# Expert tiles grouped by shared weights, with three weight buffers and an early part of the plan

**Profiler page.** One profiled execution on the slowest core, in us unless ns is written; L12 is line 12 of the kernel. 1 busy time (PEld: TensorE's weight loads), 2 busy tenths in 40 slices (PEclk: granted clock), 3 DMA queues, 4 the chain that ended last, 5 costly groups with the idle time before them and its releaser, 6 DMA issues.

```text
span 3401.1 us, 78002 instructions
## 1 busy us (share of the span) xinstructions
PE 2615.6 (77%) x33890; PEld 1936.5 (57%) x33890; DVE 1759.1 (52%) x3974; ACT 1202.0 (35%) x2396; POOL 609.8 (18%) x621
## 2 busy tenths in 40 slices
PE   3458878877896888788787969886687646779998
PEld 3244556456645655575466456555544546668887
DVE  4554766485658556765856585566439421111111
ACT  0322454255326333642553263335125412212221
POOL 0003300600060034006100600340010011102222
PEclk8667987888697979768986979797688768889999
DMA  2122201411130132013112301320110067667665
GB/s 78 32 64 57 51 2 55 103 20 45 49 77 9 45 76 57 2 46 100 33 45 50 76 9 45 75 51 2 57 63 2 7 206 235 207 232 213 199 202 152
DMA packets 230150, 266.00 MB, mean 78 GB/s; under 512 B 148064, under 2 KB 175600, under 8 KB 227440
## 3 DMA queue, kind: packets, MB, share of 16 engines
q1 hardware_dynamic: 214464, 234.79, 24.0%
q0 software_dynamic: 15344, 26.22, 3.2%
HBM read 211.41 MB, written 53.76 MB: 78 GB/s over the span
## 4 chain that ended last, share of the span: by engine, by line
PE 57%; DVE 19%; ACT 9%; DMA 7%; issue 5%; SPq 2%; POOL 0%; DVEq 0%; ACTq 0%
PE banks L1964 19%; DMA arena<-in_cols 6%; PE banks L2489 6%; PE banks L2508 4%; PE banks L2279 4%; PE banks L2196 3%; PE banks L2299 2%; PE banks L2304 2%; DVE hT L1530 2%; PE banks L2231 2%; PE banks L2066 1%; PE banks L2038 1%; PE banks L2107 1%; ACT arena L895 1%; ACT ring L895 1%
## 5 line engine op out<-in xcount | busy, mean ns | idle before, releaser
L2489 PE MATMUL banks<-arena 128*128 128x256 f32 (+1 forms) x1472 | 282.8, 357 | 88.3 <-DMA arena<-in_cols 88.2
L1873 POOL DMA_INDIRECT h_d<-h_tok,pos_now x64 | 66.0, 1031 | 1453.4 <-DVE pos_now L1715 1436.4
L2489 PEld LDWEIGHTS banks<-arena 128*128 128x128 f32 x1472 | 252.0, 213 | 120.0 <-DMA arena<-in_cols 98.0
L1082 ACT ACTIVATE arena<-banks,arena 128x256 f32<-128x256 f32 (+1 forms) x368 | 136.3, 421 | 520.3 <-PE banks L2489 520.3
L1964 PE MATMUL banks<-hT,ring 128*128 128x512 f32 x640 | 297.8, 622 | 7.8 <-DVE arena L1380 7.8
L2279 PE MATMUL banks<-arena 32*32 32x64 f32 (+2 forms) x6144 | 185.6, 294 | 144.5 <-ACT arena L906 64.5
L2279 PEld LDWEIGHTS banks<-arena 32*32 32x32 f32 (+2 forms) x6144 | 165.0, 175 | 182.2 <-issue 103.3
L2508 PE MATMUL banks<-arena 128*128 128x256 f32 x1136 | 252.6, 379 | 0.0
L2279 PE MATMUL banks<-arena,xn 32*32 32x64 f32 (+2 forms) x6144 | 166.3, 289 | 109.8 <-DVE xn L1538 58.6
L1964 PE MATMUL banks<-arena,ring 128*128 128x512 f32 x512 | 224.0, 595 | 6.2 <-ACT arena L852 6.2
L2508 PEld LDWEIGHTS banks<-arena 128*128 128x128 f32 x1136 | 212.4, 190 | 27.1
(11 more groups left out here) (364 smaller groups left out, 4827.6 us busy)
## 6 DMA issues: line engine op xcount, KB each, us to landing
arena<-in_w_ring SPq DMA_DIRECT2D x92, 1024.0 KB, 7.3
ring<-in_w_ring SPq DMA_DIRECT2D x104, 512.0 KB, 4.3
arena<-h_d SPq DMA_DIRECT2D x25, 516.0 KB, 4.0
n_d<-NA SPq DMA_DIRECT2D x8, 1024.0 KB, 3.9
arena<-n_d SPq DMA_DIRECT2D x16, 512.0 KB, 8.1
u_d<-arena SPq DMA_DIRECT2D x8, 1024.0 KB, 3.9
NA<-u_d SPq DMA_DIRECT2D x32, 256.0 KB, 5.6
arena<-in_b SPq DMA_DIRECT2D x46, 128.0 KB, 8.0
```

Of the source, the lines that this page charges most:

```text
L1082: ins_ = act.activation(hid1[:, i % 2, t, 0:SPAN[i] * P], bank[pair][:, half * T1:half * T1 + SPAN[i] * P], ACT.Gelu, bias=b1[:, i % 2, t: ...
L2489: i_ = mm(bank[t // 2][:, (t % 2) * T1:(t % 2) * T1 + n], w1[:, i % 2, t // 4, at_:at_ + P], h_cols[:, i % 2, k, 0:n], start=(k == 0), sto ...
```

**Timings so far.**

| what | us |
|---|---|
| median of 3 runs | 3398.45 |
| lowest and highest | 3397.02, 3399.81 |
| profiled execution, own time | 3402.84 |
| its span in the trace | 3401.1 |
| TensorE busy in the span | 2615.6 |
| VectorE busy in the span | 1759.1 |
| ScalarE busy in the span | 1202.0 |

**Task.**

```python
def _L1_ffn_ref(x, uzman_embeddings, W1, b1, W2, b2, onbellek_durumu):
    tokens = x.reshape(-1, D)
    global_idx, weights = _route(tokens, uzman_embeddings, onbellek_durumu)
    h = jnp.einsum('nd,edh->enh', tokens, W1) + b1[:, None, :]
    h = jax.nn.gelu(h, approximate=False)
    out_all = jnp.einsum('enh,ehd->end', h, W2) + b2[:, None, :]
    out_sel = out_all[global_idx, jnp.arange(N)[:, None]]
    out = jnp.sum(weights[..., None] * out_sel, axis=1)
    return out.reshape(B, S, D)
...
h = _layernorm(x, axis=-1) * (1 + cb) + sb
x = x + gb * _L1_ffn_ref(h, ...)
```

**Patch.** Tiles are now cut as up to 9 pairs of full tiles (512 rows of one expert, which share one load of weights), 7 single full tiles and 21 half tiles. These are 37 groups with one weight load each, and still 46 tiles. There are three weight buffers, placed in memory that other buffers no longer use. The half tiles stand between the full ones, and the last three tiles are full. Seven pairs exist whatever the last segment holds, and the plan for them is made inside the last segment; the rest of the plan follows behind it, on VectorE behind the third tile's column copy. The first two tiles' rows are turned ahead of the last layer norm; their hidden products and Gelus stand behind that layer norm and behind the router.

```diff
+EARLY1 = certain(2 * T1, ROWS1 - 2 * NT)
+TWICE = certain(2 * T1, ROWS1)
+SINGLE = certain(T1, ROWS1 - 2 * T1 * TWICE)
+HALVES = (ROWS1 - 2 * T1 * TWICE - T1 * SINGLE + E1 * (P - 1)) // P
+LISTS = ((EARLY1, 2 * T1), (TWICE - EARLY1, 2 * T1), (SINGLE, T1), (HALVES, P))
+AFTER = (0, 0, 2, 2, 2, 2, 3, 3, 3, 1, 1, 1, 1, 0, 0, 0)
+WBUF = 3
...
+                if rest and not nxt:
+                    sp.wait_ge(plan_ok.handle, 1)
+                    sp.wait_ge(h_out.handle, h_out.base(seg))
+                    load_w1(0)
+                    for i in range(2):
+                        load_rows(i)
+                    load_w2(0)
...
-            load_w1(0)
-            load_w2(0)
+            for g in range(1, WBUF):
+                load_w1(g)
+                if g == 1:
+                    for i in range(2, ROWBUF):
+                        load_rows(i)
+                load_w2(g)
+            sp.wait_ge(plan_ok.handle, 2)
             sp.wait_ge(h_out.handle, h_out.base(NSEG))
             for e in range(E1):
                 r = sp.value_load(pad_i[0:1, e:e + 1], min_val=0, max_val=E1 * REGION - P)
                 sp.dma_start(h_d[bass.ds(r, P)], zeros).then_inc(*up16(zero_out))
...
+            for i, (g, _) in enumerate(TILES):
+                if i:
                     sp.wait_ge(y_ok.handle, i)
+                if i + ROWBUF - 1 == SPAN.index(1):
+                    sp.wait_ge(zero_out.handle, 16 * (E1 + 1))
+                if i and i + ROWBUF - 1 < NTILES:
+                    load_rows(i + ROWBUF - 1)
+                if i and ENDS[i - 1] and TILES[i - 1][0] + WBUF < TILES1:
+                    load_w2(TILES[i - 1][0] + WBUF)
...
+                if ENDS[i] and g + WBUF < TILES1:
                     sp.wait_ge(hid1_ok.handle, 4 * (i + 1))
+                    load_w1(g + WBUF)
```

```diff
 ScalarE, in the last segment
                 if rest:
                     norm_modulate(3, 1, 2)
+                    if not nxt:
+                        gelu_tile(0)
...
                     take_rows(0)
+                    if not nxt:
+                        gelu_tile(1)
 VectorE, in the last segment, then behind it
+                    if not nxt:
+                        plan_ahead()
                     for hg in range(HG):
                         state_step(hg)
                     residual(2, (0, 1), 1, 0, "b_out")
+                    if not nxt:
+                        for i in range(2):
+                            columns(i)
                     layer_norm(3)
...
+            for i, (g, _) in enumerate(TILES):
+                if i + 2 < NTILES:
                     columns(i + 2)
+                if i == 0:
+                    plan_rest()
 TensorE, in the last segment, then behind it
                     tokens((0, 1), y3T, w_out)
+                    if not nxt:
+                        turn_tile(0)
+                        turn_tile(1)
...
                 if rest:
                     turn_rows(3)
+                    if not nxt:
+                        hidden(0)
...
                     i_.then_inc(*up(router))
+                    if not nxt:
+                        turn_tokens(0)
+                        hidden(1)
...
-            turn_tile(0)
-            turn_tile(1)
-            hidden(0)
-            for i in range(TILES1):
-                if i + 1 < TILES1:
+            for i, (g, _) in enumerate(TILES):
+                if 2 <= i + 1 < NTILES:
                     hidden(i + 1)
```

More of the change, by code:

```diff
@@ L57, with certain @@
 REGION = B * L + T1
[L58 to L65, removed]
+ROWS1 = 2 * B * L
+def certain(size, left):
+    return -(-(left - E1 * (size - 1)) // size)
+EARLY1 = certain(2 * T1, ROWS1 - 2 * NT)
[3 more added lines that the diff above has]
+LISTS = ((EARLY1, 2 * T1), (TWICE - EARLY1, 2 * T1), (SINGLE, T1), (HALVES, P))
+TILES1 = sum(n for n, _ in LISTS)
+AFTER = (0, 0, 2, 2, 2, 2, 3, 3, 3, 1, 1, 1, 1, 0, 0, 0)
+assert len(AFTER) == TWICE + SINGLE and sum(AFTER) == HALVES
+NEXT_HALF = itertools.count(TWICE + SINGLE)
+GROUPS = [slot for t, n in enumerate(AFTER) for slot in (t, *itertools.islice(NEXT_HALF, n))]
+assert sorted(GROUPS) == list(range(TILES1))
+TILES = [(g, part) for g, slot in enumerate(GROUPS) for part in range(2 if slot < TWICE else 1)]
+ENDS = [n + 1 == len(TILES) or TILES[n + 1][0] != g for n, (g, _) in enumerate(TILES)]
+SPAN = [2 if GROUPS[g] < TWICE + SINGLE else 1 for g, _ in TILES]
+NTILES = len(TILES)
+DIRECT = NTILES - SPAN[::-1].index(1)
 ROWBUF = 4
+WBUF = 3
 HW, TOKEN, SHARE_A, SHARE_GAP, SECOND = 2 * D + 4, 2 * D, 2 * D + 1, 2 * D + 2, 2 * D + 3
 UNITS = 2 * B * L // P // 2 + 1
+MOST = (2 * B * L // T1 // 4, 2 * B * L // T1 // 4, ROWS1 // T1 - 2 * TWICE, ROWS1 // P - 4 * TWICE - 2 * SINGLE)
 SLOT = 1024
@@ L201, in build @@
         Qc = sb("Qc", [P, KC, B, SEG])
-        VK = sb("VK", [P, 2, B, D])
-        Kp = sb("Kp", [P, KC, B, P])
+        keys = sb("keys", [P, 2 * B * D + KC * B * P])
+        VK = keys[:, 0:2 * B * D].rearrange("p (x b d) -> p x b d", x=2, b=B)
+        Kp = keys[:, 2 * B * D:].rearrange("p (k b t) -> p k b t", k=KC, b=B)
         NA = sb("NA", [P, 2, H0, B, CH])
@@ L339, in build @@
[L339 to L344, removed]
+        hid1, o = carve(o, [P, 2, HT1, T1])
+        h_cols, o = carve(o, [P, 2, KC, T1])
+        w1_, o = carve(o, [P, 2, SLOT])
+        w2_, o = carve(o, [P, 2, SLOT])
+        h_rows_, o = carve(o, [P, ROWBUF - 2, 2, HW])
+        assert o <= 12288
@@ new lines, in build @@
+        y_rows, o = carve(13312, [P, 2, 2, D])
+        zeros, o = carve(o, [P, HW])
+        NA_flat = NA[:, :, :, :, :].rearrange("p x h b t -> p x (h b t)")
+        w1 = [NA_flat[:, 0].rearrange("p (n c) -> p n c", n=2), w1_, ring[:, 0:2]]
+        w2 = [NA_flat[:, 1].rearrange("p (n c) -> p n c", n=2), w2_, ring[:, 2:4]]
+        h_rows = [keys[:, i * 2 * HW:(i + 1) * 2 * HW].rearrange("p (j d) -> p j d", j=2) for i in range(2)]
+        h_rows += [h_rows_[:, i] for i in range(ROWBUF - 2)]
@@ new lines, in build, with piece @@
+        Qc_flat = Qc[:, :, :, :].rearrange("p k b t -> p (k b t)")
+        b1 = [Qc_flat[:, i * HT1:(i + 1) * HT1] for i in range(WBUF)]
+        b2 = [Qc_flat[:, P + i * D:P + (i + 1) * D] for i in range(WBUF)]
+        S0_flat = S0[:, :, :, :].rearrange("p k b t -> p (k b t)")
+        small = [0]
+        def piece(shape):
+            n = int(np.prod(shape))
+            flat = S0_flat[:, small[0]:small[0] + n]
+            small[0] += n
+            names = "abc"[:len(shape)]
+            return flat if len(shape) == 1 else flat.rearrange(f"p ({' '.join(names)}) -> p {' '.join(names)}",
+                                                               **dict(zip(names, shape)))
@@ L345, in build @@
+        row_at = piece([2, 2])
+        share = piece([2, 2])
+        match = piece([TILES1])
+        num = piece([2, TILES1])
+        done_ = piece([HALVES, E1])
+        over = piece([E1, max(MOST)])
+        sizes = piece([UNITS])
+        upto = piece([2, E1, E1])
+        per = piece([10, E1])
         row_at = row_at.bitcast(U32)
@@ L489, in build @@
         plan_ok = signal("plan_ok")
+        planned = signal("planned")
         zero_out = signal("zero_out")
-        w1_in = [signal(f"w1_in{i}") for i in range(2)]
-        w2_in = [signal(f"w2_in{i}") for i in range(2)]
+        w1_in = [signal(f"w1_in{i}") for i in range(WBUF)]
+        w2_in = [signal(f"w2_in{i}") for i in range(WBUF)]
         rows_in = [signal(f"rows_in{i}") for i in range(ROWBUF)]
@@ L564, in _, with load_w1, load_w2, load_rows @@
                     sp.dma_start(H3[:, g, b, 1:3], ins["h0"][:, g]).then_inc(tables_in.handle, 16)
+            def load_w1(g):
+                e = sp.value_load(plan_i[0:1, 0, GROUPS[g]:GROUPS[g] + 1], min_val=0, max_val=E1 - 1)
+                both = ins["w_ring"][bass.ds(e * 4 + EXPERT_AT, 2)]
+                sp.dma_start(w1[g % WBUF], both.rearrange("n p c -> p n c")).then_inc(*up16(w1_in[g % WBUF]))
+                sp.dma_start(b1[g % WBUF], ins["cols"][:, bass.ds(e * HT1 + COLS["b1"][0], HT1)])\
+                    .then_inc(*up16(w1_in[g % WBUF]))
+            def load_w2(g):
+                e = sp.value_load(plan_i[0:1, 0, GROUPS[g]:GROUPS[g] + 1], min_val=0, max_val=E1 - 1)
+                both = ins["w_ring"][bass.ds(e * 4 + EXPERT_AT + 2, 2)]
+                sp.dma_start(w2[g % WBUF], both.rearrange("n p c -> p n c")).then_inc(*up16(w2_in[g % WBUF]))
+                sp.dma_start(b2[g % WBUF], ins["b2"][bass.ds(e, 1)].rearrange("a d -> (a d)").partition_broadcast(P))\
+                    .then_inc(*up16(w2_in[g % WBUF]))
+            def load_rows(i):
+                g, part = TILES[i]
+                r = sp.value_load(plan_i[0:1, 1, GROUPS[g]:GROUPS[g] + 1], min_val=0, max_val=E1 * REGION)
+                n = SPAN[i]
+                sp.dma_start(h_rows[i % ROWBUF][:, 0:n],
+                             h_d[bass.ds(r + part * T1, n * P)].rearrange("(j p) d -> p j d", p=P))\
```

(141 more changed lines are left out.)

115 lines of the change are left out of this document (12 added, 103 removed).

**Effect.** The changed kernel takes 3242.09 us, the median of 4 runs (3239.75 to 3242.61), against 3399.13 us for the kernel before beside it.

What follows compares the result with a forecast made beforehand. Weight transfers were taken to hold the half tiles behind the last layer norm. Saved: 63 us of waits and 52 at the head, together 115; given back 30: 3398 - 115 + 30 = 3313 us, range 3285 to 3345.

Steps and rivals of the forecast that it cites:

- At the 211 GB/s of the half-tile stretch: Half tiles behind the last layer norm: a full tile with three halves needs 50 us of transfers against 41; 63 us saved.
- slower case: Transfers stay the limit with 88 us of waits, early products delay the router 28 us: about 3407 us; slower 0.02.
- Spacing the half tiles and dropping 9 loads: Expert layer: 9 of 46 weight loads dropped and halves between full tiles, with a third buffer, save 63 of 88 us.
- A half tile priced at 9.0 us of products: Expert layer: TensorE busy 9.0 us per half tile; the tiles and their products stay the same.
- I put 16 us on the last segment's chain: Last segment: two early hidden products ahead of router and rank product, at clock 0.50, cost 16 us.
- the 14 us that I set for what they bring: First two tiles' hidden products: moved ahead of the 38 us wait for rows, they save 14 us.
- The rows' wait of 38 us goes: Head of the expert layer: the guaranteed pairs remove the 38 us wait for the first row tiles.
- 14 us come back for the second part of the plan: VectorE ahead of the first result: 75 small steps, roughly 25 us, half showing, with the stall behind: 14 us given back.

**Why the prediction was wrong.**

The direction was right and the size was not: 85 us less were forecast, 157 came. The main cause of the outcome is that W1 no longer arrives late. Before the change SyncE issued it behind the wait for the previous tile's result, although its buffer was free already: 5.2 us from the end of a product to the issue of its b1, 8.55 us to landing, against about 7.5 us of products per half tile. So TensorE waited some 7 us at every second half tile. The third buffer lets TensorE go through a whole further group of tiles before the late load is needed. With two buffers in the changed kernel, all else kept, the time went back up by 112 us, and with nothing but W1's issue moved ahead of that wait the old kernel took 3301.8 us, 104 us less. In the change itself the waits for W1 fell from 88.2 to 0.9 us. Moving the issue is not part of the change; it shows what the third buffer makes harmless.

- **"At the 211 GB/s of the half-tile stretch" the transfers would need 50 us for a single full tile with three halves, so 25 of the 88 us of waits stay.** This step failed. The rate was read as a capacity, but it was the demand of a late issue. With all half tiles in a row the changed kernel moved 320 GB/s in the middle of them, with 11.5 us of waits for weights in all, and the old kernel with W1 issued first moved 305 GB/s through its half tiles. With half the bytes for half tiles the old kernel still waited 26.8 us in them (63.2 before). The wait that was left is 0.9 us, so 24 us were missed here. The forecast had the cause at hand: in its slower case "the loads queue behind waits for results", but it kept that for a case in which the third buffer would not help. Nor do all of the 88 us lie in the half tiles, as it had them: 18 lie in the full tiles.
- **Spacing the half tiles and dropping 9 loads as the reasons for the saving.** Undoing the spacing alone cost about 5 us, within the noise, undoing the sharing alone about 15 us, with intervals that just overlap, most of it in one wait of 17.3 us at the head, where the change waits 8.3. Both are reserves beside the third buffer. Half tiles in a row, unshared and unspaced, waited 10.5 us with three buffers, where the old kernel's half tiles waited 63.2 with two; the buffer in the old kernel by itself, and both reserves undone together, have no run.
- **A half tile priced at 9.0 us of products, before and after alike.** This step failed as well: a term was missing. In the old kernel the 32 hidden products of a half tile took 6.11 us behind a wait of 6.56 us, and 3.73 us without one: a wait costs TensorE's clock too. The expert products took 541.0 us before and 515 us after (468.6 and 29.1 behind the ranks, 16.25 inside the last segment and 1.0 of turned rows), 26 us less at a clock of 0.98 instead of 0.93. The other products of the last segment (router, turned rows, ranks) gave another 7 us. Nearly the same busy time, 24 us, vanished when W1's issue alone was moved. The Trainium skill, "TensorE: Matmul & The Clock Gate", section "Loop structure matters more than you think", says that a long wait for a DMA ahead of the products lets the clock fall to half, so that they run cold; these traces agree, by the 6.11 us at a granted clock of 0.60 against 3.73 us at 1.00.
- **"I put 16 us on the last segment's chain" for the first products at clock 0.50.** This was too dear: they delayed the end of the ranks by 1.6 us. The first of them took 9.18 us and not 14, the second 7.07 us at full clock, and the router's products between them took 3.8 us instead of 7.1, as the clock was up. Moving them back out of the segment cost about 7 us by the trace and 5 us by the totals. That is less than the 14 us that I set for what they bring, and part of the reason is that the stall behind the plan was 8.3 us with them inside the segment and 5.3 us with them behind it.
- **The rows' wait of 38 us goes, and 14 us come back for the second part of the plan.** Nearly right: 6.6 us of wait for rows and 1.7 us of issue were left, 8.3 us. The 69 small steps of that part took 15.7 us (2723.0 to 2738.7), where I had put 75 at roughly 25 us; by my own rate, 27 in 12 us, it should have been 33. The rows stood behind the nine writes of padding rows, which SyncE issues from 2739.5 to 2749.3 us. With this the head gave 30 us.

In sum, the stretch from the last layer norm's transposes on has 87 us of W1 waits, 30 us at the head, 34 us of TensorE's busy time and 4 us of smaller idle time less, together its 155 us. That is 70 us more than the forecast's 85. 24 of them are waits for W1, 26 the clock under the expert products and 6 the rows and the plan. The last 14 are the last segment with the early products: a loss of 2 us by the forecast (14 against 16) and a gain of 12 by the trace, of which moving the early products out gave up 7 and the other 5 have no run of their own. Nor was the early plan tried by itself, so its share in the 30 us rests on the trace alone.

**What to carry to other kernels.**

When an engine waits for a load, look at when the load was issued and at what its issuer was waiting for, before taking the rate of the stretch for the limit of the transfers; a load whose buffer is free must not stand behind a wait that belongs to another. The Trainium skill, "DMA: Bandwidth & Descriptors", section "Rules for kernel authors", puts it as issuing the DMA early and waiting late, and this case agrees: with three lines of the old kernel moved, so that W1 is issued early, it took 104 us less. And price the products behind a removed wait at the duration that they have without one, as the clock comes back with it.

**What the runs showed of the hardware.**

- With 512 KB for 1 MB in each weight load of the half tiles, the b1 column issued behind W1 landed in a median of 5.2 us after its issue (20 loads) where it took 9.1 us (21 loads). That is less time, but not half.
- After short waits the clock is not the same each time. The old kernel with half the weight bytes for half tiles shows both behind waits of two to three us, a granted clock of 1.00 under the first products and 0.69 under the second:

```profile
2841.48 3.84 PE L2491 MATMUL banks<-arena 128*128 128x128 f32 x32 [3.13 <-DMA arena<-in_cols]
...
2914.14 5.46 PE L2491 MATMUL banks<-arena 128*128 128x128 f32 x32 [2.16 <-DMA arena<-in_cols]
```

- Filling TensorE with products of other work made the router's own small products faster, 3.58 to 1.85 us and 3.55 to 1.93 us as the granted clock of the stretch went from 0.50 to 0.88, so that 16.25 us of added work cost its chain 1.6 us.
